# A feed-forward block on one core: the up-projection as seven block products over pairs of groups

## The edit

The feed-forward pass goes over eight pairs of groups instead of sixteen groups. The input of a pair (512 features x 1024 tokens) and the columns of the first weight that belong to hidden tiles k and k + 8 are each taken as 2 x 2 blocks, and their product is made with seven block products instead of eight (the Winograd form of Strassen's scheme): sums and differences of blocks of the weight, sums and differences of blocks of the input, and five additions of results on VectorE (`u2`, `u3` and three hidden blocks), three of the seven products being added on top in PSUM. The pass has 64 steps (`LAST`), eight for each pair; a step makes seven products of six matmuls for `up`, and then the `down` products of the step before it, 24 matmuls for each of the two groups.

- The seven weight blocks are joined and split on GpSimd during the attention passes (`split`, 44 units of 128x512), stored to DRAM (`store`), and streamed to SBUF: 1.75 MiB for `up` and 1 MiB for `down` per step, each in two buffers.
- The input blocks of a pair are differenced (`differ`) and their low parts made (`low`) on GpSimd, in instructions of 1024 elements a partition; the high parts are made on ScalarE.
- `down` starts its four PSUM banks anew in each step and for each group, and VectorE adds them to the tokens each time (`add_lowered`, eight a step).
- The order of the norms changes: those of a pair are spread over the steps of the next pair (`norms`), and the last pair's eight blocks are handled at the end (`finish`).
- Buffers are placed by hand over those of the attention passes, and the loop over groups is written out.

```diff
-            self.raw = sb("ffn_weight_raw", [P, C, D], F32)
-            second_2 = block_of("w2_1")
-            self.hidden = sb("hidden", [P, 2, GT], F32)
-            self.hidden_hi = sb("hidden_hi", [P, 2, GT])
-            self.hidden_lo = sb("hidden_lo", [P, 2, GT])
-            others = [block_of(n) for n in ("w1_2", "w2_2", "w1_3", "w2_3")]
-        first, second, third = ((m.weight_hi[w], m.weight_lo[w]) for w in "vkq")
-        self.w1 = [first, third, others[0], others[2]]
-        self.w2 = [second, second_2, others[1], others[3]]
...
+    FACTORS = 7
+    UP_UNITS = 4 * 7
+    DOWN_UNITS = 16
+    UNITS = UP_UNITS + DOWN_UNITS
+    PLACE = (0, 2, 3, 1, 6, 4, 5)
...
+    def store(self, sp, unit):
+        sp.wait_ge(self.unit_ready, unit + 1)
+        for part in range(2):
+            data = self.part[:, unit % 2, part, :].bitcast(F32)
+            if unit < self.UP_UNITS:
+                batch = unit // 7
+                j, q = batch % 2, batch // 2
+                slab = self.up[4 * q:4 * q + 4, :, self.PLACE[unit % 7], j, part, :].rearrange("s p m -> p s m")
+                data = data.rearrange("p (s m) -> p s m", s=4)
+            else:
+                f = unit - self.UP_UNITS
+                slab = self.down[f % 8, :, f // 8, part, :]
+            sp.dma_start(slab, data).then_inc(self.kept, 16)
+    def split(self, pool, unit):
+        a11, a21, a12, a22 = (self.raw[:, i, :] for i in range(4))
+        step = unit % 7 if unit < self.UP_UNITS else None
+        batch = unit // 7 if unit < self.UP_UNITS else 4 + (unit - self.UP_UNITS) // 4
+        pool.wait_ge(self.raw_in, 32 * (batch + 1))
+        if step is None:
+            data = self.raw[:, (unit - self.UP_UNITS) % 4, :]
+        else:
+            data = (a11, self.joint[:], a21, a11, self.joint[:], a12, a22)[step]
+        if step == 1:
+            self.nc.gpsimd.tensor_tensor(data, a11, a21, ALU.subtract).then_inc(self.joined, 1)
+        if step == 2:
+            self.nc.gpsimd.tensor_tensor(data, a21, a22, ALU.add).then_inc(self.joined, 1)
+        if step == 3:
+            self.nc.gpsimd.tensor_tensor(data, a21, a11, ALU.subtract).then_inc(self.joined, 1)
+        if step == 4:
+            self.nc.gpsimd.tensor_tensor(data, a12, a11, ALU.subtract).then_inc(self.joined, 1)
+        if step in (1, 2, 3, 4):
+            pool.wait_ge(self.joined, 4 * batch + step)
+        wait(pool, self.kept, 32 * (unit - 1))
+        hi, lo = (self.part[:, unit % 2, part, :] for part in range(2))
+        self.nc.gpsimd.tensor_copy(hi, data).then_inc(self.unit_hi, 1)
+        pool.wait_ge(self.unit_hi, unit + 1)
+        self.nc.gpsimd.tensor_tensor(lo, data, hi.bitcast(F32), ALU.subtract).then_inc(self.unit_ready, 1)
...
+        self.data = (self.b11, self.t2, self.b12, self.t1, self.b21, self.t4, self.b22)
...
+    def differ(self, pool, p):
+        for s in self.nodes_in:
+            pool.wait_ge(s, 16 * (p + 1))
+        self.nc.gpsimd.tensor_tensor(self.t1, self.b12, self.b11, ALU.subtract).then_inc(self.differed, 1)
+        self.nc.gpsimd.tensor_tensor(self.b12, self.b22, self.b12, ALU.subtract).then_inc(self.differed, 1)
+        pool.wait_ge(self.differed, 4 * p + 1)
+        self.nc.gpsimd.tensor_tensor(self.t2, self.b22, self.t1, ALU.subtract).then_inc(self.differed, 1)
+        pool.wait_ge(self.differed, 4 * p + 3)
+        self.nc.gpsimd.tensor_tensor(self.t4, self.b21, self.t2, ALU.subtract).then_inc(self.differed, 1)
+    def high(self, act, p, i):
+        if i == 0:
+            act.wait_ge(self.nodes_in[0], 16 * (p + 1))
+        if i == 1:
+            act.wait_ge(self.differed, 4 * p + 4)
+        self.nc.scalar.copy(self.parts[i][:, 0], self.data[i]).then_inc(self.high_ready, 1)
+    def low(self, pool, p, i):
+        pool.wait_ge(self.high_ready, self.COUNT * p + i + 1)
+        self.nc.gpsimd.tensor_tensor(self.parts[i][:, 1], self.data[i], self.parts[i][:, 0].bitcast(F32),
+                                     ALU.subtract).then_inc(self.ready, 1)
...
+    def units_of(g, section):
+        if g < NG:
+            unit = 2 * (g % 4) + section - 2
+            return [7 * (g // 4) + unit] if unit < 7 else []
+        if section == 3 or g == last_group - 1:
+            return []
+        first = feed_forward.UP_UNITS + (g - NG) + (1 if g > NG else 0)
+        return [first, first + 1] if g == NG else [first]
...
         def body(g, parity, before, own, after):
-            if ends(g):
-                return
             value_low(g, parity, 1)
-            split_source(g, parity, range(0, 2))
+            if not at(g, last_group - 1):
+                split_source(g, parity, range(0, 2))
             add_bias(g, 1)
             value_low(g, parity, 2)
-            split_source(g, parity, range(2, 4))
+            if not at(g, last_group - 1):
+                split_source(g, parity, range(2, 4))
             add_bias(g, 2)
             if not starts(g):
                 inverse_spread(pool, g - 1)
             value_low(g, parity, 3)
+            if own == 1:
+                for unit in units_of(g, 2):
+                    feed_forward.split(pool, unit)
             if own == 1 and after == 1:
                 split_queries(g + 1)
             add_bias(g, 3)
+            if own == 0:
+                for unit in units_of(g, 2):
+                    feed_forward.split(pool, unit)
+            if after == 2:
+                operands.low(pool, 0, 0)
+                pool.wait_ge(weighed, C * (last_group - 1))
+                operands.differ(pool, 0)
+                for i in range(1, operands.COUNT):
+                    operands.low(pool, 0, i)
...
+            if own == 0:
+                for unit in units_of(g, 3):
+                    feed_forward.split(pool, unit)
...
+        def add_lowered(n, side, b):
+            p = n // SETS
+            data = held(p, side)
+            dve.wait_ge(lowered, lowered_count(n, side, b))
+            if n % SETS == 0:
+                dve.wait_ge(biased, block_count(p, side, b))
+            else:
+                dve.wait_ge(summed, lowered_count(n - 1, side, b))
+            nc.vector.tensor_tensor(data[:, b, :], down_bank[b][:], data[:, b, :], ALU.add).then_inc(summed, 1)
...
+        for n in range(LAST):
+            p, k = n // SETS, n % SETS
+            count = weights.FACTORS * n
+            adds = n >= 1
+            if n == 0:
+                attention["mask_last"](dve)
+            else:
+                raise_low(n - 1, 1)
+            if n == 2:
+                attention["centre"](dve)
+            if p >= 1:
+                norms(p - 1, k, 0)
+            dve.wait_ge(multiplied, count + 2)
+            dve.wait_ge(moved, n + 1)
+            nc.vector.tensor_tensor(u2, bank_c[:], sixth, ALU.add).then_inc(combined, 1)
+            dve.wait_ge(multiplied, count + 3)
+            dve.wait_ge(combined, SUMS * n + 1)
+            nc.vector.tensor_tensor(u3, bank_b[:], u2, ALU.add).then_inc(combined, 1)
+            dve.wait_ge(multiplied, count + 4)
+            dve.wait_ge(combined, SUMS * n + 2)
+            nc.vector.tensor_tensor(hidden[1][:, 1, :], bank_a[:], u3, ALU.add).then_inc(combined, 1)
+            if n == 0:
+                attention["low_last"](dve, 0)
+                attention["low_last"](dve, 1)
+            if p >= 1:
+                norms(p - 1, k, 1)
+                norms(p - 1, k, 2)
+            dve.wait_ge(multiplied, count + 6)
+            nc.vector.tensor_tensor(hidden[0][:, 1, :], bank_b[:], u2, ALU.add).then_inc(combined, 1)
+            if p >= 1:
+                norms(p - 1, k, 3)
+            dve.wait_ge(multiplied, count + 7)
+            nc.vector.tensor_tensor(hidden[1][:, 0, :], bank_a[:], u2, ALU.add).then_inc(combined, 1)
+            if n < 2:
+                attention["add_last"](dve, 2 + n)
+            if adds:
+                add_lowered(n - 1, 0, 0)
+                add_lowered(n - 1, 0, 1)
+            if p >= 1:
+                norms(p - 1, k, 4)
+            if adds:
+                add_lowered(n - 1, 0, 2)
+                add_lowered(n - 1, 0, 3)
+            raise_low(n, 0)
+            if adds:
+                add_lowered(n - 1, 1, 0)
+                add_lowered(n - 1, 1, 1)
+            if p >= 1:
+                norms(p - 1, k, 5)
+            if adds:
+                add_lowered(n - 1, 1, 2)
+                add_lowered(n - 1, 1, 3)
+        raise_low(LAST - 1, 1)
         finish()
...
-        def up(g, parity, c):
-            if c == 0:
-                pe.wait_ge(source_ready, C * (before + g) + C)
-            if starts(g) and c % 4 == 0:
-                pe.wait_ge(weights.ready, c + 2)
-            wait(pe, activated, FC * g + c - 1)
-            products = [p for k in range(C)
-                        for p in parts([w[:, k, (c % 4) * P:(c % 4 + 1) * P] for w in weights.w1[c // 4]],
-                                       [s[parity][:, k, :] for s in (source_hi, source_lo)])]
```

(247 more changed lines are left out.)

718 lines of the change are left out of this document (363 added, 355 removed).

## The program it belongs to

```python
# x: (64, 128, 512), adj: (64, 128, 128)
edge = ln(attn(lin(x, n2e_q), lin(x, n2e_k), lin(x, n2e_v), adj.transpose(0, 2, 1)) + x, norm1)
node = ln(x + attn(lin(x, e2n_q), lin(edge, e2n_k), lin(edge, e2n_v), adj), norm2)
h = gelu(node @ ffn_w1.T + ffn_b1)           # 512 -> 2048, exact gelu
out = ln(node + h @ ffn_w2.T + ffn_b2, norm3)  # 2048 -> 512
return layernorm(x + out)
```

## The kernel as it stood

| | before |
|---|---|
| median of three runs | 2903.56 us |
| span of the profiled execution | 2901.9 us |
| TensorE (PE) busy | 2857.1 us, 98% |
| VectorE (DVE) busy | 1743.3 us, 60% |
| ScalarE (ACT) busy | 1548.8 us, 53% |
| GpSimd (POOL) busy | 1103.0 us, 38% |
| chain that ended last, up (L1319) / down (L1335) | 24% / 24% of the span |
| DMA | 296.08 MB, mean 102 GB/s |

### One profiled run, no edit

How to read it: one execution, slowest core, us unless ns; L and a number is a source line. 1 busy time by engine, 2 the same in 40 slices (tenths; PEclk the granted TensorE clock), 3 DMA queues, 4 the chain that set the end, 5 groups by cost and what they waited for, 6 DMA issues and landing times.

```text
span 2901.9 us, 50570 instructions
## 1 busy us (share of the span) xinstructions
PE 2857.1 (98%) x17920; PEld 2398.4 (83%) x17920; DVE 1743.3 (60%) x5680; ACT 1548.8 (53%) x4138; POOL 1103.0 (38%) x999
## 2 busy tenths in 40 slices
PE   9999999999999999999989999999999999999997
PEld 7888888888888888888877888888888888888886
DVE  7888888888888888888853233332233332233333
ACT  6777777777878788787853222222222222222221
POOL 4443444434455565455603321233321233321233
PEclk9999999999999999999999999999999999999998
DMA  7555555555666677666643110101110101110201
GB/s 201 124 125 121 128 117 124 122 123 124 157 161 168 160 182 174 162 168 158 181 135 109 58 59 30 58 29 58 58 58 29 58 29 58 58 58 29 72 2 58
DMA packets 488013, 296.08 MB, mean 102 GB/s; under 512 B 278912, under 2 KB 410112, under 8 KB 487808
## 3 DMA queue, kind: packets, MB, share of 16 engines
q1 hardware_dynamic: 487808, 293.49, 38.7%
HBM read 159.21 MB, written 67.11 MB: 78 GB/s over the span
## 4 chain that ended last, share of the span: by engine, by line
PE 96%; DVE 2%; ACT 1%; issue 0%; DMA 0%; POOL 0%; SPq 0%; POOLq 0%; DVEq 0%; ACTq 0%
PE proj L871 35%; PE proj L1319 24%; PE score L1335 12%; PE proj L1335 12%; PE score L923 6%; PE att_out L855 5%; PE att_turn L837 2%; ACT att_probs L518 0%; DVE ffn_stats L1219 0%; DVE weight_v_lo L719 0%; DVE att_p_lo L770 0%; DMA att_weight_v_raw<-in_n2e_v_w 0%; DMA nodes_t<-turned 0%; DVE att_q_lo L750 0%; DVE att_probs L761 0%
## 5 line engine op out<-in xcount | busy, mean ns | idle before, releaser
L1255 DVE TENSOR_TENSOR hidden_lo<-hidden,hidden_hi 128x512 fp32r<-128x512 f32 x256 | 188.4, 736 | 940.6 <-ACT hidden_hi L1107 940.6
L1114 ACT ACTIVATE hidden<-proj,ffn_bias 128x512 f32<-128x512 f32 x256 | 176.6, 690 | 992.8 <-PE proj L1319 992.8
L518 ACT ACTIVATE att_probs<-att_probs,att_minus_max 128x128 f32<-128x128 f32 x1024 | 397.3, 391 | 87.7 <-DVE att_minus_max L761 87.7
L770 DVE TENSOR_TENSOR att_p_lo<-att_probs,att_p_hi 128x512 f16<-128x512 f32 x256 | 211.9, 866 | 152.8 <-ACT att_p_hi L525 152.8
L1174 POOL TENSOR_TENSOR source_lo<-source_raw,source_hi 128x512 fp32r<-128x512 f32 x60 | 79.5, 1325 | 451.9 <-ACT source_hi L1125 451.9
L618 POOL CAST att_v<-att_v_rest 128x512 bf16<-128x512 f32 x128 | 96.6, 754 | 384.0 <-DVE att_v_rest L737 384.0
L761 DVE CUSTOM_DVE_ANT_0 att_probs<-score,att_mask 128x128 f32<-128x128 f32 x1024 | 225.0, 285 | 20.4 <-PE score L923 20.1
L475 ACT ACTIVATE turned<-att_turn,att_shift,att_gain 128x128 f32<-128x128 f32 x512 | 192.9, 458 | 76.1 <-PE att_turn L837 70.3
L871 PE MATMUL proj<-weight_v_hi,source_hi 128*128 128x512 f32 x512 | 215.9, 422 | 7.2 <-DVE weight_v_lo L719 7.2
L633 POOL TENSOR_TENSOR source_lo<-source_raw,source_hi 128x512 fp32r<-128x512 f32 x128 | 163.4, 1300 | 129.2 <-ACT source_hi L540 129.2
L871 PE MATMUL proj<-weight_v_hi,source_lo 128*128 128x512 f32 x512 | 202.1, 395 | 0.0
(11 more groups left out here) (149 smaller groups left out, 8269.6 us busy)
## 6 DMA issues: line engine op xcount, KB each, us to landing
att_tokens<-in_x SPq DMA_DIRECT2D x128, 256.0 KB, 3.2
edges_t<-turned SPq DMA_DIRECT2D x64, 256.0 KB, 2.7
source_raw<-edges_t SPq DMA_DIRECT2D x16, 1024.0 KB, 5.9
att_query_raw<-in_x_t SPq DMA_DIRECT2D x16, 1024.0 KB, 7.5
nodes_t<-turned SPq DMA_DIRECT2D x64, 256.0 KB, 2.8
source_raw<-nodes_t SPq DMA_DIRECT2D x16, 1024.0 KB, 6.1
normed<-nodes SPq DMA_DIRECT2D x16, 1024.0 KB, 5.6
ffn_weight_raw<-in_x SPq DMA_DIRECT2D x16, 1024.0 KB, 8.1
```

The source lines that it names most:

```text
L518: nc.scalar.activation(probs[:, j, :], probs[:, j, :], ACT.Exp, bias=minus_max[:, j:j + 1], scale=-1.0, accum_out=row_sum[:, side, j:j + 1 ...
L770: nc.vector.tensor_tensor(p_lo[:, 4 * h:4 * h + 4, :], probs[:, 4 * h:4 * h + 4, :], p_hi[:, 4 * h:4 * h + 4, :], ALU.subtract).then_inc(p ...
L1114: nc.scalar.activation(hidden[:, c % 2, :], up_bank[c % 2][:], ACT.Gelu, bias=bias_1[:, c:c + 1]).then_inc(activated, 1)
L1255: nc.vector.tensor_tensor(hidden_lo[:, c % 2, :], hidden[:, c % 2, :], hidden_hi[:, c % 2, :].bitcast(F32), ALU.subtract).then_inc(hidden_ ...
```

## Timing with the edit

Change in run time: -0.2%.

The changed kernel takes 2897.2 us (median of eleven runs) against 2902.77 us of the kernel before beside it: ratio 0.998, 95% interval 0.9973 to 0.9988. It is faster by 5.6 us. The forecast was 2839 us, 64 us faster.

A forecast was written before the change was run, and what follows sets the result against it. The prediction took TensorE to set the pace where the change acts. From 2903.6 us it took off 86.9 for matmuls and added 11 for the tail, 3 for the change of stages and 8 for attention: 2839 us, range 2825 to 2866.

The forecast's parts named there:

- 22 us of losses: Whole kernel: time given back against the saving, 11 us in the tail, 3 at the change of stages, 8 in attention.
- The saving: Feed-forward up-projection: 3072 matmuls become 2688, all 384 on the path, at 0.226 us each 86.9 us less.
- I expect the 0.226 us to hold: Feed-forward steps: TensorE keeps starting a matmul every 0.226 us, so a step of 90 takes 20.4 us.
- VectorE with 16 of 20.4 us: Feed-forward step: VectorE's additions, sums, low parts and norms take some 16 us, close but below TensorE's 20.4 us.
- Attention at 8 us: Attention: about 115 us of GpSimd splits, ordered with work VectorE waits for, and 31 MB more DMA cost 8 us.
- The change of stages at 3 us: Between attention and feed-forward: turns of the last group's results wait on VectorE and ScalarE, costing 3 us.
- The tail at 11 us: Kernel end: eight blocks give about 17 us more work, the longer last down-projection covers some 6, leaving 11 us.
- The forecast way to a slower kernel: Attention: splits and stores delay each group by 3 us, 96 us over 32 groups, 2924 us in all; slower 0.04.

## Afterwards

### Why the prediction was wrong

The change makes 384 of 17920 matmuls unnecessary, and the forecast took 86.9 us for them and 22 us of losses: 2839 us. The kernel took 2897.2 us against 2902.8. The saving itself came as forecast, but 81 us of losses stood against it. The main cause is that TensorE's matmuls got slower where their two operands start at unlike phases of the address, which the forecast had at nothing: with tiles at multiples of 128 bytes the changed kernel took 2879.0 us. Beside it stand the splits on GpSimd next to a nearly full VectorE (2882.7 us without them) and a first weight load that was queued too late (2887.3 us with it issued earlier). All three put right together gave 2841.5 us, 55.7 us less. That run leaves out the making of the weight blocks, which the kernel needs and the forecast priced at 8 us, so it shows where the time went and not a time that the change can reach; that it comes so near to 2839 is partly luck, as some losses in it are smaller and some larger than forecast. Point by point:

- **The saving: right.** 384 matmuls at 0.2267 us are 87.0 us, and all lay on the path: TensorE is busy for all of 1700 to 2000 us in both kernels.
- **"I expect the 0.226 us to hold": this is the largest step that failed.** A matmul of 512 columns took 0.2333 us where of its moving and its stationary operand one starts at 32 and the other at 0 mod 64. A step took 20.79 us instead of 20.40, 25 us over 64 steps. Moving all large tiles to multiples of 128 bytes, with 96 bytes left free in one place, brought the step to 20.40 us and the kernel to 2879.0; moving the tiles of the kernel before by 32 bytes cost it 23.8 us. The argument looked only at who might be late (VectorE with 16 of 20.4 us, the streamed weights), and there it was nearly right: with aligned tiles and the same streaming, 190 GB/s in all, the 0.2267 us were reached, and only at five changes of pair did TensorE lose 0.6 to 0.7 us to VectorE.
- **Attention at 8 us: right in kind, too small.** The last group started 21.1 us later. Without making, loading and storing the weight blocks it started 14.0 us sooner than that, and the kernel took 2882.7 us. The forecast counted GpSimd's free time, but the loss sat in VectorE: its subtraction of two SBUF inputs went from 836 to 1066 ns on the mean, and VectorE already was at 640 of 750 us. Those subtractions that met no instruction of GpSimd kept their 684 ns; those that did took 1462 ns, and there were more of them. This agrees with the Trainium skill, "SBUF — State Buffer", section "Who interferes with whom", by which a VectorE instruction with two SBUF inputs and a GpSimd instruction that reads SBUF block each other for a whole instruction; the instruction with one input in PSUM stayed at 685 ns. A third part of the 21 us, mainly the query projections, is again addresses: both causes had to go before a group took 45.31 us as before.
- **The change of stages at 3 us: wrong, it was 20.** The forecast followed VectorE and ScalarE and left out SyncE's queue. There the first slab of streamed weights stood behind the store of a turned tile, was issued at 1507.2 us, and TensorE stood idle for 14.1 us from 1503.6. Issued 21 us sooner it was not waited for at all, only the second slab was, for 2.9 us, and the kernel took 2887.3. The rest lies mainly in the last attention group, where GpSimd makes the first operands: VectorE's pair of subtractions there took 5.57 us, during which GpSimd was in instructions of up to 2.8 us, and TensorE waited 7.6 us, where the longest such wait before was 4.2. No run changed that alone; it is read from the trace.
- **The tail at 11 us: near.** From the start of the last down-projection to the end, less its matmuls, it is 34.0 us against 19.1: 15 us. VectorE's eight blocks follow each other as computed, and they also hold back TensorE's last additions, by 5.0 and 1.4 us.
- **The forecast way to a slower kernel** (3 us lost in each attention group) came as some 0.7 us a group. Its sum of 2924 us leaves out the 3 us of the change of stages; with them it is 2927.

### What to carry to other kernels

When a change moves buffers, look at their start addresses beside its instructions: where a TensorE that never waits starts fewer matmuls in the same time at the same clock, compare the phases of moving and stationary operand. Large operands at 0 mod 128 were the fastest here, for float32r matmuls of 512 columns. Work given to an engine with free time is not free if its neighbour is nearly full: price it by the neighbour's instructions with two SBUF inputs, 1.46 us instead of 0.68 for each that it meets here. And follow the queue that issues a new stream's first load as closely as the engines; one wait ahead of it cost 14.1 us of idle TensorE here.

### What the runs showed of the hardware that was not expected

- Matmuls of 512 columns in float32r start 0.2267 us apart where both operands are at 0 mod 128 (a mean of 0.2268 over 4833 from 1700 to 2800 us in the kernel with the 96 bytes), or both at 64. With one at 32 and one at 0 mod 64 it is 0.2333 to 0.234 us, in either role. With moving at 64 and stationary at 0 mod 128 it is 0.233, and the other way round 0.229. Clock and busy share show nothing of it; the count of matmuls in a stretch does.
- Aligned operands are not all: in the attention passes of the kernel before, with all large tiles at 0 mod 128, the matmuls of the key and value projections, which follow matmuls of other shapes, started 0.2295 us apart, those of the query projections 0.2267 (850 to 1400 us). The cause was not looked for.
- The Trainium skill, "SBUF — State Buffer", section "Who interferes with whom", says "PE and ACT never wait on anyone". No run here shows TensorE slowed by another engine or by DMA: at 190 GB/s it kept 0.2267 us. In the steps of the feed-forward pass what slowed it were its own two operands.
